# A Mamba scan kernel: dt's bf16 parts made one step later, silu products one scan later, one dt transfer per quarter

## What was changed

The `hi` part of dt was made by ACT near the end of the step that makes dt (after the 20th unit, `ahead(19)`); it is now made in the following step after `ahead(3)`. `mid` goes from `ahead(7)` to `ahead(9)`, `rest` and `low` on POOL one slot later (`k` 1 and 4 to 2 and 5), and the stores of the first two parts later in the sync queue. The product `conv_x` comes after scan 5 instead of 4, `silu_z` after scan 9 instead of 8, PE's `in_z` after `ahead(8)` instead of `ahead(7)`, and the three pieces of ACT for z move one `ahead` later. A quarter of dt is loaded by one transfer that repeats its 6 source rows three times, where there were three transfers of 6 rows; the semaphore counts follow.

```diff
--- before.py
+++ after.py
@@ -409,10 +409,8 @@
 
             def load_dt(s, q):
                 row = sp.snap(s)
-                for k in range(3):
-                    sp.dma_start(dtr[32 * q + 6 * k:32 * q + 6 * k + 6, :],
-                                 dt_home[ds(row, 1), :, 32 * q:32 * q + 32, :]
-                                 .rearrange("o r d t -> (o r) (d t)")).then_inc(dtr_ld[q], 16)
+                rows = dt_home[ds(row, 1), :, 32 * q:32 * q + 32, :].rearrange("o r d t -> o r (d t)")
+                sp.dma_start(dtr[32 * q:32 * q + KD - 1, :], rows.broadcast_to([3, 6, 32 * GT])).then_inc(dtr_ld[q], 16)
 
             def load_bc(s, par):
                 row = sp.snap(s)
@@ -479,7 +477,6 @@
                 load_drive(s, 5)
                 if prev_pre:
                     store_pack(s + (LEAD - 1), (par + LEAD - 1) % 2)
-                    store_part(s + (LEAD - 1), 0)
                 if more:
                     sp.wait_ge(b_ready, s * 8 + 1)
                     need(sp, cw_ready, s)
@@ -493,6 +490,8 @@
                     load_dt(s + 1, 1)
 
                 load_drive(s, 7)
+                if prev_pre:
+                    store_part(s + (LEAD - 1), 0)
                 if tail_post:
                     store_x(s - 2)
                     if g == 1 and L > 0:
@@ -508,16 +507,14 @@
                     load_dt(s + 1, 2)
 
                     load_drive(s + 1, 1)
-                if prev_pre:
-                    store_part(s + (LEAD - 1), 1)
-
-                if more:
+
                     load_drive(s + 1, 2)
                     sp.wait_ge(filled, s * NU + (NU + units_to(128)))
                     if fresh:
                         load_a(L + 1, 3)
                     load_dt(s + 1, 3)
                 if prev_pre:
+                    store_part(s + (LEAD - 1), 1)
                     store_part(s + (LEAD - 1), 2)
                 if g == 0 and L > 0:
                     sp.wait_ge(o_mm, NG * L)
@@ -647,7 +644,7 @@
             def fill(s, L, u):
 
                 if first_of(u) % 32 == 0:
-                    pe.wait_ge(dtr_ld[first_of(u) // 32], s * 48 + 48)
+                    pe.wait_ge(dtr_ld[first_of(u) // 32], s * 16 + 16)
                     pe.wait_ge(aw_ld[first_of(u) // 32], 16 * L + 16)
                 pe.wait_ge(scanned, s * NU + (u - 2 + NU))
                 at = u % 3 * 1024
@@ -764,11 +761,11 @@
 
                 ahead(7)
                 old_sums(17, 21)
+
+                ahead(8)
+                old_sums(21, 25)
                 if has_pre:
                     in_z(r, pr)
-
-                ahead(8)
-                old_sums(21, 25)
 
                 ahead(9)
                 old_sums(25, 29)
@@ -1122,6 +1119,8 @@
                 ahead(2)
 
                 ahead(3)
+                if prev_pre:
+                    hi(q)
 
                 ahead(4)
                 if has_pre:
@@ -1138,20 +1137,20 @@
                     sig_x(r)
 
                 ahead(7)
-                if prev_pre:
-                    mid(q)
 
                 ahead(8)
+
+                ahead(9)
                 if has_pre:
                     up_z(r)
                     exp_z(r)
-
-                ahead(9)
+                if prev_pre:
+                    mid(q)
+
+                ahead(10)
                 if has_pre:
                     log_z(r)
                     sig_z(r)
-
-                ahead(10)
 
                 ahead(11)
                 if has_post:
@@ -1186,8 +1185,6 @@
                 ahead(18)
 
                 ahead(19)
-                if has_pre:
-                    hi(r)
 
                 ahead(20)
                 if has_post:
@@ -1410,9 +1407,9 @@
                 r, pr = s + LEAD, (par + LEAD) % 2
                 for u in range(NU):
                     scan(s, u)
-                    if u == 4 and has_pre:
+                    if u == 5 and has_pre:
                         conv_x(r, pr)
-                    if u == 8 and has_pre:
+                    if u == 9 and has_pre:
                         silu_z(r, pr)
                     if u == 10 and has_post:
                         gate_sums(s - 1)
@@ -1583,9 +1580,9 @@
                     if has_pre and k == 6:
                         dt_sum(r, pr)
                         dt_times_x(r, pr)
-                    if prev_pre and k == 1:
+                    if prev_pre and k == 2:
                         rest(q)
-                    if prev_pre and k == 4:
+                    if prev_pre and k == 5:
                         low(q)
 
             layer_steps(run, pool.Fori)
```

## What the kernel has to compute

```python
def _mamba_block(x, in_w, cw, cb, xw, dw, db, alog, dvec, ow, g, b):
    xz = x @ in_w
    xm, z = jnp.split(xz, 2, axis=-1)              # 256 channels each
    conv = depthwise_causal_conv(xm, cw)           # 4 taps
    xc = jax.nn.silu(conv + cb)
    Bp, Cp = jnp.split(xc @ xw, 2, axis=-1)        # 64 states each
    dt = jax.nn.softplus(xc @ dw + db)
    A = -jnp.exp(alog)
    # for every token: h is 256 channels x 64 states for each image
    #   h = exp(dt * A) * h + (dt * xc) * B
    #   y = sum over states of h * C, + dvec * xc
    y = scan(xc, dt, Bp, Cp, A, dvec) * jax.nn.silu(z)
    return _layer_norm(y @ ow + x, g, b)
for i in range(4):
    x = _mamba_block(x, ...)
```

## The kernel as it stood

| What | before |
| --- | --- |
| median of 3 runs | 6867.99 us |
| the profiled execution | 6852.09 us |
| its span in the profile | 6850.3 us |
| PE / DVE / POOL / ACT busy, of the span | 86% / 74% / 69% / 53% |
| between 1000 and 5600 us: PE / DVE / POOL / ACT busy | 4001.94 / 3917.36 / 3803.22 / 2652.73 us of 4600 |
| granted TensorE clock in that stretch, share of full speed | 0.94 |
| DMA share in that stretch | 0.79 |

### Profiler output for the unedited kernel

One profiled execution on the slowest core, in us unless ns is written; L12 is line 12 of the kernel. 1 busy time (PEld: TensorE's weight loads), 2 busy tenths in 40 slices (PEclk: granted clock), 3 DMA queues, 4 the chain that ended last, 5 costly groups with the idle time before them and its releaser, 6 DMA issues.

```text
span 6850.3 us, 244736 instructions
## 1 busy us (share of the span) xinstructions
PE 5860.6 (86%) x97840; PEld 4586.3 (67%) x97840; DVE 5077.1 (74%) x4051; ACT 3626.1 (53%) x6620; POOL 4694.6 (69%) x1545
## 2 busy tenths in 40 slices
PE   6698888888988888888888888888888888869789
PEld 5576666666766666666666666666666666657577
DVE  1297877888988888888888888888888888731221
ACT  0265555555655555555555555556555555434344
POOL 0287878778888888788888888888888888700000
PEclk8698999989999999999999999999999999879889
DMA  8687777777887877778877777788787778700000
GB/s 230 180 254 222 234 225 229 233 228 237 259 250 244 247 238 240 236 240 253 246 240 241 240 238 241 240 255 253 243 249 244 243 240 244 228 10 4 15 3 4
DMA packets 618403, 1438.87 MB, mean 210 GB/s; under 512 B 205241, under 2 KB 304514, under 8 KB 606466
## 3 DMA queue, kind: packets, MB, share of 16 engines
q1 hardware_dynamic: 617362, 1423.32, 67.5%
HBM read 1296.66 MB, written 126.21 MB: 208 GB/s over the span
## 4 chain that ended last, share of the span: by engine, by line
POOL 23%; issue 22%; PE 21%; DMA 11%; DVE 9%; SPq 8%; ACT 5%; ACTq 0%; DVEq 0%; POOLq 0%
POOL ring L1542 21%; DMA ring<-dtx_home 9%; DVE big L1388 8%; SPq L406 6%; PE ps L928 4%; PE ps L619 3%; PE ps L919 3%; ACT ps L1047 3%; PE ps L660 3%; PE ps L677 3%; PE ps L578 1%; POOL dt L1548 1%; SPq L413 1%; POOL lo L1564 1%; PE ps L844 0%
## 5 line engine op out<-in xcount | busy, mean ns | idle before, releaser
L1388 DVE TENSOR_TENSOR_SCAN big<-ps,ring 128x780 f32<-128x780 f32 (+2 forms) x2688 | 4652.8, 1788 | 609.3 <-ACT ps L1047 547.4
L1542 POOL TENSOR_TENSOR ring<-ring,bcin 128x2080 f32<-128x2080 f32 x1024 | 4351.2, 4257 | 951.6 <-DMA ring<-dtx_home 948.9
L1047 ACT ACTIVATE ps<-ps 128x780 f32<-128x780 f32 (+2 forms) x2688 | 2192.0, 816 | 1758.1 <-PE ps L660 1748.1
L677 PE MATMUL ps<-big,cw 128*22 128x64 f32 x66560 | 2562.2, 304 | 10.5 <-DVE yg L1394 2.9
L660 PE MATMUL ps<-dtr,aw 19*128 19x130 bf16 (+2 forms) x19072 | 1530.1, 214 | 727.3 <-DVE big L1388 541.6
L677 PEld LDWEIGHTS ps<-big,cw 128*22 128x22 f32 x66560 | 1826.1, 117 | 279.4 <-issue 55.3
L660 PEld LDWEIGHTS ps<-dtr,aw 19*128 19x128 bf16 x19072 | 1058.0, 95 | 1344.2 <-DVE big L1388 916.2
L619 PE MATMUL ps<-pack,wl 128*128 128x130 f32 (+3 forms) x2048 | 417.6, 367 | 30.9 <-DMA pack<-x_home 17.7
L619 PEld LDWEIGHTS ps<-pack,wl 128*128 128x128 f32 x2048 | 358.8, 264 | 71.3 <-issue 39.0
L1036 ACT ACTIVATE hi<-dt 128x260 bf16<-128x260 f32 x128 | 53.9, 421 | 578.1 <-POOL dt L1548 578.1
L1513 DVE SCALAR_TENSOR_TENSOR ring<-ps,ring 104x128 f32<-104x128 f32 x320 | 90.1, 344 | 363.4 <-PE ps L928 363.4
(11 more groups left out here) (182 smaller groups left out, 3669.6 us busy)
## 6 DMA issues: line engine op xcount, KB each, us to landing
ring<-dtx_home SPq DMA_DIRECT2D x4096, 260.0 KB, 4.2
dtr<-dt_home SPq DMA_DIRECT2D x1536, 48.8 KB
zx_home<-pack SPq DMA_DIRECT2D x128, 462.0 KB, 6.1
zxin<-zx_home SPq DMA_DIRECT2D x128, 330.0 KB, 4.5
big<-in_x SPq DMA_DIRECT2D x48, 784.0 KB, 10.4
bcin<-zx_home SPq DMA_DIRECT2D x128, 132.0 KB, 5.1
dtx_home<-dtx SPq DMA_DIRECT2D x128, 130.0 KB, 4.9
pack<-x_home SPq DMA_DIRECT2D x129, 65.0 KB, 4.5
```

Source lines behind the costliest of these rows:

```text
L677: mm = nc.tensor.matmul(ys[32 * (st % 4):32 * (st % 4) + RW, at * HD:(at + 1) * HD], cw[:, RW * t + RW - 2 - 2 * k:RW * t + 2 * RW - 2 - 2 ...
L1047: nc.scalar.activation(unit_ring(u), unit_ring(u), ACT.Exp).then_inc(a_ready, 1)
L1388: nc.vector.tensor_tensor_scan(states[b][:, unit_cols(u)], unit_ring(u), ring[:, unit_cols(u)], 0.0, ALU.mult, ALU.add).then_inc(scanned, 1)
L1542: nc.gpsimd.tensor_tensor(at, at, row, ALU.mult).then_inc(b_ready, 1)
```

## On the chip

Run time went up by 1.8%.

The changed kernel took 6980.66 us (median of 4 runs, 6970.57 to 6999.38), the kernel before 6864.61 us (median of 4). The ratio is 1.0182, with a 95% interval of 1.016 to 1.0204.

The account below looks back on a forecast made before the run. The prediction took a closed loop with no engine full, stretched by engines held in program order. Of 6.2 us DVE waits it counted 2.7 us a step: 6868 - 128 x 2.7 = 6522, predicted 6520 us, range 6370 to 6740.

Parts of the forecast that it names:

- 6.2 us a step: DVE's forecast idle time: 4.4 us a step waiting for decays plus 1.8 us for the sigmoid before conv_x.
- 2.7 us of that: Part of DVE's 6.2 us idle counted as coming back each step, taking the step from 44.2 to 41.5 us.
- the way to the other side: Slower case: dt_product on PE waits for scan 9 and silu_z, drive loads keep the old pace; 6996 us, slower 0.07.
- the sum: Forecast arithmetic: 128 x 2.7 = 346 us off 6868 us, giving 6522 us.
- The waits at `hi` and for the sigmoid before conv_x: ACT's 4.7 us a step before hi goes; one more scan, about 1.8 us, covers DVE's 1.8 us sigmoid wait.
- 2.7 us a step off the sync queue: Single dt transfer removes two of three issues, about 0.7 us per quarter, from the queue issuing drive loads.
- The loop had room: Closed loop with no engine full: DVE busy 37.7, PE 38.5 and POOL 36.6 us of a 44.2 us step.
- the other half of the way to the slower side: Drive loads keep the loop at its old pace, part of the 6996 us case; slower by over 0.2% had chance 0.07.

## Afterwards

### Why the prediction was wrong

**What was forecast.** Faster by 5%, 6520 us, with a chance of 0.07 for slower: DVE stood idle 6.2 us a step for the decays and for the sigmoid before conv_x, and 2.7 us of that was to come back in each of the 128 steps. It came out slower, 6980.66 us against 6864.61.

**The main cause.** The z pieces (PE's in projection for z, ACT's four activations, DVE's silu_z) were put one place later, and PE's `dt_product` was left where it was, though it writes to the piece of PSUM from which silu_z reads z. PE works in program order, so it stopped there until silu_z had come, and with it the matmuls behind it: a `fill` for a coming scan (DVE makes 21 scans a step) and `turn_sums`, for which DVE stops before the gate product after scan 10. With the z pieces alone later, the kernel before took 6986.75 us, a ratio of 1.0188. With the z pieces alone put back, the changed kernel took 6628.8 us, a ratio of 0.9669. The prediction saw the first half of this, PE waiting for silu_z before it may go on, and used it only as the way to the other side: "about 1 us more a step" and 6996 us. It did not name turn_sums and the gate, where DVE pays. The failing step is that the sum put this wait at nothing. Before, silu_z came behind scan 8 and PE waited for it 0 us in 4600, after 2.1 us a step, and DVE at the gate 2.6 us. From silu_z to the gate DVE was left one scan of 2.04 us, while PE's dt_product, fill and turn_sums take 3.25 us at full rate. A wait of 1.2 us a step at the gate could be worked out from the trace of before alone; with the z pieces alone later it was 1.4 us, and the step grew by 1.1.

**The second cause: the later `mid`, `rest` and `low`.** The sum left these out as well. dt is split in three parts, `hi`, `mid` and a last one, one after the other: ACT makes `hi`, POOL subtracts it (`rest`), ACT makes `mid` from what is left, and POOL makes the last part (`low`). The change put `rest` one of POOL's drives later, and a drive can stand waiting for its load; and it put `mid` between the second and the third activation of z. ACT stood 1.1 us a step at `mid`, with the logarithm and the last exponential of z behind it, so that silu_z and PE's dt_product waited for POOL too. The later `mid`, `rest` and `low` cost 205 us with z's pieces behind `mid` and 27 us without. Neither move explains the loss alone: both together cost 379 us, the z pieces alone 174 us, these alone 27 us. The later `hi` did not force them: with `hi` late and `mid`, `rest`, `low` and the z pieces at their old places the kernel was the fastest of all, 6601.86 us, and POOL waited for `hi` 3.5 us in a stretch of 4600. The Trainium skill ("PSUM — Partial Sum Buffer", section "Engine vs sequencer instructions") says that ScalarE's queue is strictly first in, first out, and that matmuls start and complete in program order. The trace agrees: ACT left a finished exponential of z lying for 2.89 us behind `mid`.

**The clock made it dearer.** After PE's stop of 3.89 us at 3098 us the granted clock was at its lower level, 1.2 GHz, and dt_product took 1.95 us instead of 1.16 and turn_sums 2.73 instead of 1.55. DVE's wait at the gate was 3.33 us in that step. In the whole stretch the granted clock fell from 0.94 to 0.87 and PE's busy time rose from 38.4 to 40.2 us a step, without a matmul more. The Trainium skill ("TensorE: Matmul & The Clock Gate", section "HAM oscillation — how this bites in real kernels") says that an idle gap of TensorE that is long enough and comes back in each round of a loop brings the lower clock back in each round. The trace agrees for most rounds: PE stopped before dt_product in each of the 101 steps of the stretch, and the median of one dt_product matmul rose from 275 to 378 ns. With the z pieces alone later and a stop of 1.0 us a step the median stayed at 275 ns and the kernel was as slow, so a loss of this size comes without the lower clock in these matmuls too. The kernel before had its own: at 3096 us, where ACT's wait at `hi` ended, PE had been idle 2.86 us and the clock was at 0.50. The change took that one away and made a longer one in a worse place, in front of the matmuls that DVE waits for.

**What the good parts brought.** With the z pieces and `mid`, `rest` and `low` put back, the later hi, the later conv_x and the single transfer together gave 6601.86 us, a ratio of 0.9605, and a step of 42.0 us. The waits at `hi` and for the sigmoid before conv_x went, as forecast. That is 2.2 us a step less, near the 2.7 us of the forecast, which no row gave: it was judged from 6.2 us of waits, so the nearness is in part luck. DVE's wait for decays fell only from 4.4 to 3.0 us a step, though ACT's wait of 4.7 us at `hi` was gone; what DVE waits for in that remainder was not traced further. How much hi and conv_x each bring was not measured apart; together, with the later stores of dt's parts, they are worth 207 us (6808.44 us with the single transfer alone, 6601.86 with all three).

**The single transfer was mis-sized.** The forecast let one transfer cost a third of three, and took 2.7 us a step off the sync queue. The gain in its sum has the same size, but nothing in it says that the one is the other. One transfer of 18 rows takes 0.79 us of issue and three of 6 rows took 1.01, so that about 0.2 us a quarter is saved, 0.9 us a step. Alone it brought the kernel to 6808.44 us, a ratio of 0.9927, or 0.7 us a step.

**What was right.** The loop had room: POOL waited only 5.2 us a step for its loads in the 42.0 us step, against 7.5 before, and DVE was busy 37.7 us of it. That the drive loads would hold the loop at its old pace, the other half of the way to the slower side, did not come true in that kernel. In the changed kernel DVE itself waited for a drive only 7.0 us in 4600, but the chain of waits that ends at the gate begins with a drive of POOL, with `rest` behind it.

**What stays open.** Putting the z pieces back gives 352 us; moving DVE's gate product one scan later, with PE's stop as it was, gives 129. How the other 223 divide between the stop itself and the lower clock was not separated, because in every kernel with PE's stop the mean clock was lower too (0.87 to 0.91, against 0.93 to 0.95 without it).

### What to carry to other kernels

When a producer is moved later in one engine's order, find the first instruction that waits for it on every other engine, and count what stands behind that instruction until the next hand-over back: here one scan of 2.04 us against 3.25 us of matmuls. Do not move an instruction's followers along with it unless they need it: hi could go a step later with rest, mid and low where they were. An instruction that waits for a slow engine holds up all that stands behind it on its own engine; right in front of pieces that a third engine waits for it cost 205 us, behind them 27, and well ahead of them least of all. Test a change of several moves one move at a time: here hi, conv_x and the transfer together were worth -4%, the z pieces alone +2%, and two moves that cost 174 and 27 us apart cost 379 together.

### What the runs showed of the hardware

The granted clock fell in one place also after much shorter stops of PE. In the kernel before with the z pieces later alone, PE stopped 1.38 us at 3064 us, before a fill, and 1.22 us at 3071 us, before dt_product, then did the product's eight matmuls at full rate in 1.16 us, and only then did the clock fall: in the windows of that kernel (columns as above) it is 0.60 from 3074 to 3076 us, after 1.00 all the way from 3068. Most steps of this kernel did dt_product and turn_sums at full rate (medians as before), so a stop of this length is not always followed by the lower clock.

```profile
3070.00:3072.00 2.00, 1.34 (x32) 0.92 (x22) 2.00 (x2) 1.97 (x4) 1.23 (x1) 1.00 0.97 298
3072.00:3074.00 2.00, 1.45 (x15) 1.33 (x15) 2.00 (x3) 0.59 (x2) 2.00 (x1) 1.00 0.87 239
3074.00:3076.00 2.00, 2.00 (x13) 1.89 (x11) 0.46 (x1) 1.59 (x3) 1.00 (x1) 0.60 0.99 318
```

And the issue of a transfer on the sync queue did not cost the same for every shape: 0.79 us for one of 18 rows with a repeated source, 0.30 us (median) for one of 6 rows of the same length.
